# Moving ScalarE's activations by one slot in a state-space layer with two experts

## What was changed

The exponents are doubled in slots 6 and 7 of eight instead of 7 and 0, and none are formed in slots 0 and 1 instead of 1 and 2; the early one of a pair always goes ahead of the slot's projection on TensorE and to the head of the slot on ScalarE. The silu instructions of an octet move from slots 1 and 2 of the next eight to slots 0 and 1, and each pair waits only for its own four tiles. The silu of z moves from slot 18 to 17, softplus from slot 3 to the end of slot 2, and the squares of the gated output from slot 16 to 18. The squares' unused result goes to `y_half` instead of `z_silu`, and the waits follow.

```diff
--- before.py
+++ after.py
@@ -97,7 +97,7 @@
 
 
 
-LEAD = [4, 3, 2, 2, 2, 2, 2, 3]
+LEAD = [3, 2, 2, 2, 2, 2, 3, 4]
 
 
 def decays_of(n):
@@ -1082,9 +1082,6 @@
 
             def heads_and_octets(n, i):
 
-                if n % QH:
-                    for head in early_heads(n, i):
-                        decay_exponents(*head)
                 now = heads_at(n, i)
                 if now and now[0] < PAIRS and now[1] % 2 == 0:
                     scores(*now)
@@ -1113,9 +1110,8 @@
                     quad = quad_at(n, i)
                     if quad:
                         mix_quad(*quad)
-                    if n % QH == 0:
-                        for head in early_heads(n, i):
-                            decay_exponents(*head)
+                    for head in early_heads(n, i):
+                        decay_exponents(*head)
                     if n < XT:
                         project(i, 2 * n)
                         project_za(i, 2 * n)
@@ -1165,9 +1161,8 @@
                 quad = quad_at(n, PAIRS)
                 if quad:
                     mix_quad(*quad)
-                if n % QH == 0:
-                    for head in early_heads(n, PAIRS):
-                        decay_exponents(*head)
+                for head in early_heads(n, PAIRS):
+                    decay_exponents(*head)
                 heads_and_octets(n, PAIRS)
                 if n >= QH:
                     first_up(n - QH)
@@ -1219,7 +1214,7 @@
 
             def silu_pairs(i, q, h):
 
-                act.wait_ge(s_tap0, i * TILES + XT + (q + 1) * QT)
+                act.wait_ge(s_tap0, i * TILES + XT + q * QT + 4 * h + 4)
                 for j in (2 * h, 2 * h + 1):
                     t0 = tile_of(q * QT + 2 * j)
                     v = bc[:, t0:t0 + 2].rearrange("p a b -> p (a b)")
@@ -1235,7 +1230,7 @@
                 if i == 0:
                     act.wait_ge(s_small, 4)
                 else:
-                    act.wait_ge(s_sq, i * 4)
+                    wait_taken(act, "YH1-", i)
                 nc.scalar.activation(z_silu[:].rearrange("p a b -> p (a b)"), z_raw[:].rearrange("p a b -> p (a b)"),
                                      ACT.Silu).then_inc(s_zsilu, 1)
 
@@ -1305,15 +1300,16 @@
                 if not (i == 0):
                     act.wait_ge(s_ln2, i * 9)
                 for c in range(NBC):
-                    nc.scalar.activation(z_silu[:, c], yg[:, c], ACT.Square, accum_out=ss[:, c:c + 1]).then_inc(s_sq, 1)
+                    if c == 2:
+                        act.wait_ge(s_sq, i * 4 + 2)
+                    unused = y_half[:, (c % 2) * DM:(c % 2 + 1) * DM]
+                    nc.scalar.activation(unused, yg[:, c], ACT.Square, accum_out=ss[:, c:c + 1]).then_inc(s_sq, 1)
 
             def one_pass(i):
                 first = i == 0
                 for n in range(SLOTS):
-                    for head in last_heads(n, i) + (early_heads(n, i) if n % QH == 0 else []):
+                    for head in last_heads(n, i) + early_heads(n, i):
                         decays(*head)
-                    if n == 3:
-                        softplus(i)
                     take_octet(n, i)
                     if n == NEXT + 1:
                         take_early_x(i)
@@ -1326,17 +1322,17 @@
                     if n < XT:
                         newest_tap(i, 2 * n)
                     newest_tap(i, seq(n), n)
-                    for head in early_heads(n, i) if n % QH else []:
-                        decays(*head)
-                    if n % QT in (1, 2):
-                        q, h = (n // QT - 1) % QUADS, n % QT - 1
-                        if n > QT or not first:
-                            silu_pairs(i if n > QT else i - 1, q, h)
+                    if n % QT in (0, 1):
+                        q, h = (n // QT - 1) % QUADS, n % QT
+                        if n >= QT or not first:
+                            silu_pairs(i if n >= QT else i - 1, q, h)
                         if n == QT + 1:
                             silu_x(i)
-                        if n == 2 * QT + 2:
+                        if n == 2 * QT + 1:
                             silu_z(i)
-                    if not first and n == 2 * QT:
+                    if n == 2:
+                        softplus(i)
+                    if not first and n == 2 * QT + 2:
                         squares(i - 1)
 
             for c in range(4):
@@ -1346,13 +1342,11 @@
             for i in range(PAIRS):
                 one_pass(i)
             for n in range(LAG):
-                for head in last_heads(n, PAIRS):
+                for head in last_heads(n, PAIRS) + early_heads(n, PAIRS):
                     decays(*head)
                 take_octet(n, PAIRS)
-                if n in (1, 2):
-                    silu_pairs(PAIRS - 1, QUADS - 1, n - 1)
-                for head in early_heads(n, PAIRS):
-                    decays(*head)
+                if n in (0, 1):
+                    silu_pairs(PAIRS - 1, QUADS - 1, n)
                 if n in (4, 6):
 
                     which = (n - 4) // 2
@@ -1648,6 +1642,8 @@
                 dve.wait_ge(s_xadd, i * 4 + 2 * half + 2)
                 if half and body < PAIRS:
                     dve.wait_ge(s_xdec, body * 4 + 4)
+                if not half and i != 0:
+                    dve.wait_ge(s_sq, i * 4)
                 nc.vector.tensor_tensor(y_half[:], p_y[:], xd[:, half], ALU.add).then_inc(s_yhalf, 1)
 
             def take_y_tokens(i, half, body, tag):
```

## What the kernel has to compute

```python
def ssm(u):
    x, B, C, z, A = split(layernorm(u) @ W_in.T)
    A = -softplus(A);  z = z + z_bias
    x, B, C = split(silu(conv_b + causal_conv4(concat(x, B, C))))
    Y_diag = einsum('bclhn,bcshn,bhcls,bcshp->bclhp', C, B, exp(segsum(A)), x)
    Y_off  = C @ (state of the chunk before) * exp(cumsum(A))
    yg = (Y_diag + Y_off + D * x) * silu(z)
    return yg * rsqrt(mean(yg * yg) + 1e-5) * rms_w @ W_out.T
x = u + layernorm(ssm(u))
e = argmax(softmax(layernorm(x) @ Wg.T))      # two experts, gelu and relu
x = x + layernorm(expert_e(layernorm(x)))
```

## The kernel as it stood

| | |
|---|---|
| median of 3 runs | 1280.36 us (1279.25 to 1280.53) |
| profiled execution | 1280.18 us, span 1278.4 us |
| TensorE busy | 1143.3 us (89%) |
| VectorE busy | 1032.6 us (81%) |
| ScalarE busy | 780.6 us (61%) |
| GpSimd busy | 483.8 us (38%) |
| chain that ended last, by engine | PE 48%, ACT 20%, DVE 17%, issue 10% |

### One profiled run, no edit

The page is one execution under the profiler, slowest core; times in us unless marked ns, Lnnn a source line. Parts: engine busy times, 40 slices in busy tenths (PEclk is TensorE's granted clock), DMA queues, the critical chain, the costliest instruction groups (busy, mean ns, idle before and its releaser), DMA issues.

```text
span 1278.4 us, 26461 instructions
## 1 busy us (share of the span) xinstructions
PE 1143.3 (89%) x10320; PEld 891.5 (70%) x10320; DVE 1032.6 (81%) x1910; ACT 780.6 (61%) x1158; POOL 483.8 (38%) x551
## 2 busy tenths in 40 slices
PE   3789989998998899899989998999899889999995
PEld 2566767676776676667666776677667668899994
DVE  5878978888988898888988898899888854776573
ACT  3377567656766666666666666666666762554552
POOL 2032313522261226132613160326032526667756
PEclk9899999999999999999999999999999988999998
DMA  7000000100000001000100010001000031113111
GB/s 236 8 2 3 17 9 3 35 18 9 19 19 17 9 19 31 6 9 19 35 2 9 18 35 6 4 19 35 8 3 18 20 123 34 50 56 94 50 34 50
DMA packets 33035, 38.06 MB, mean 30 GB/s; under 512 B 2676, under 2 KB 31508, under 8 KB 32400
## 3 DMA queue, kind: packets, MB, share of 16 engines
q1 hardware_dynamic: 32480, 35.33, 9.0%
q0 software_dynamic: 432, 1.05, 0.5%
HBM read 28.24 MB, written 9.18 MB: 29 GB/s over the span
## 4 chain that ended last, share of the span: by engine, by line
PE 48%; ACT 20%; DVE 17%; issue 10%; POOL 3%; DMA 1%; SPq 1%; ACTq 0%; POOLq 0%; DVEq 0%
PE p_proj L880 17%; DVE bc L1626 7%; ACT bc L1226 6%; PE p_proj L266 6%; ACT bc L1217 5%; PE p_y L1000 4%; PE p_g L984 3%; ACT L1226 3%; PE p_d L970 3%; PE p_g L266 3%; PE p_t L1058 2%; DVE decay L1632 2%; PE p_t L880 2%; ACT decay L1255 2%; PE p_t L1021 2%
## 5 line engine op out<-in xcount | busy, mean ns | idle before, releaser
L1626 DVE SCALAR_TENSOR_TENSOR bc<-p_proj,cw,bc 128x510 f32<-128x510 f32 (+2 forms) x768 | 562.1, 741 | 120.3 <-ACT bc L1217 113.0
L1393 POOL TENSOR_SCALAR_AFFINE_SELECT decay<-decay 128x512 f32<-128x512 f32 x256 | 165.9, 650 | 625.4 <-ACT decay L1255 625.4
L1217 ACT ACTIVATE bc<-p_proj,cb,cw 128x512 f32<-128x512 f32 x256 | 198.4, 775 | 244.6 <-PE p_proj L880 244.6
L880 PE MATMUL p_proj<-xh_hi,w_hi 128*128 128x512 f32 x544 | 242.4, 446 | 22.9 <-DVE bc L1626 12.8
L880 PE MATMUL p_proj<-xh_hi,w_lo 128*128 128x512 f32 x544 | 217.0, 399 | 0.0
L880 PE MATMUL p_proj<-xh_lo,w_hi 128*128 128x512 f32 x544 | 216.4, 398 | 0.0
L1255 ACT ACTIVATE decay<-p_d 128x512 f32<-128x512 f32 x256 | 151.9, 593 | 72.1 <-PE p_d L970 71.7
L1632 DVE TENSOR_TENSOR decay<-p_g,decay 128x512 f32<-128x512 f32 x256 | 174.4, 682 | 11.0 <-PE p_g L984 10.9
L984 PE MATMUL p_g<-bc 64*128 64x128 f32 x2048 | 153.0, 287 | 16.1 <-DVE decay L1632 15.5
L984 PEld LDWEIGHTS p_g<-bc 64*128 64x128 f32 x2048 | 129.5, 190 | 52.4 <-issue 51.6
L880 PEld LDWEIGHTS p_proj<-xh_hi,w_hi 128*128 128x128 f32 x544 | 103.8, 191 | 68.5 <-DVE bc L1626 23.3
(11 more groups left out here) (168 smaller groups left out, 2084.8 us busy)
## 6 DMA issues: line engine op xcount, KB each, us to landing
bc<-w_tiles SPq DMA_DIRECT2D x4, 1088.0 KB, 11.7
x_in<-u SPq DMA_DIRECT2D x8, 512.0 KB, 3.9
z_raw<-u SPq DMA_DIRECT2D x8, 512.0 KB, 4.3
x_dram<-u_norm SPq DMA_DIRECT2D x8, 512.0 KB, 3.2
x_in<-x_dram SPq DMA_DIRECT2D x8, 512.0 KB, 3.9
bc<-x_dram SPq DMA_DIRECT2D x8, 512.0 KB, 4.9
out<-bc SPq DMA_DIRECT2D x8, 512.0 KB, 3.2
d_mov<-cs_dram SPq DMA_DIRECT2D x64, 12.0 KB
```

The source lines that it names most:

```text
L880: r = nc.tensor.matmul(out, x, y, start=(k == 0 and m == 0), stop=(last and m == 2))
L1217: nc.scalar.activation(dst, p_proj[m % 2][:], ACT.Identity, bias=cb[:, m:m + 1], scale=cw[:, m, TAPS - 1:TAPS]).then_inc(s_tap3, 1)
L1393: pool.affine_select(out=v, in_=v, compare_op=ALU.is_ge, fill=0.0, base=0, pattern=[[0, NBC], [1, P]], channel_multiplier=-1).then_inc(s_m ...
L1626: nc.vector.scalar_tensor_tensor(out=d3[:, :, shift:], in0=src[:, :, :SEQ - shift], scalar=cw[:, m, w:w + 1], in1=d3[:, :, shift:], op0=AL ...
```

## Expected

TensorE was taken as busiest, just ahead of a loop through ScalarE's newest tap and VectorE's three taps. Up to 26 us plus some 10 us made 36 us, halved to 18 us: 1262 us, between 1240 and 1284; faster 0.71.

## Timing with the edit

Slower: a run takes 3.0% more time than it did.

The changed kernel takes 1319.14 us (median of 5 runs, 1315.78 to 1320.99) against 1280.53 us before, measured with it: 1.0299 times, 95% interval 1.0287 to 1.0312. The profiled span went from 1278.4 to 1314.0 us.

The account below looks back on a forecast made before the run.

Parts of the forecast that it names:

- The idle time of the B transposes would go: B transposes on TensorE, waiting for ScalarE's activations: 0.8 us idle in each of 32 octets should go, up to 26 us.
- Half of the gains would be kept: Of 36 us of gains, 18 us kept, since VectorE's taps still wait for ScalarE's newest tap, late by the same load.
- My bad case: TensorE's exponential wait before slot 6's projection costs 1 us in 32 octets, transposes' gain lost in VectorE's loop: about 1295 us; slower 0.18.
- The squares out of the way ahead of the third octet's silu: Moving the squares frees 2.4 us of ScalarE just ahead of the third octet's activation.
- The doubled exponents, no gain and no loss: Exponents sharing one PSUM bank: TensorE's 20.5 us wait shrinks in slot 7, returns in slot 6; net nothing.
- The head of a pass, 1 to 2 us better: Activations, softplus and next exponents start where TensorE has two projections: may spare 1 to 2 us a pass, some 10 us.

## Review

### Why the prediction was wrong

**The main cause.** In each slot TensorE does one projection, ScalarE writes the newest convolution tap from it, and VectorE adds the other taps and so frees the bank for a later projection. The tiles of eight slots are an octet; ScalarE activates them by four silu, in two pairs, and forms the exponentials of the heads with another table in between. The change turns ScalarE's list by one slot against TensorE's, and two pieces of it land in worse places. The silu's table load lands in slot 0 of eight. There TensorE does the mixing matmuls ahead of the projection and then goes straight to the next one, so before the change the newest taps of slots 0 and 1 followed in 1.93 us (in the fourth octet). Now 1.28 us of table load and 2.0 us of silu stand between them: 4.00 us. VectorE's taps come late, and the projection that waits for its bank with them: TensorE's idle time ahead of projections rose from 22.9 to 55.8 us. With the table loaded ahead of the newest tap, and nothing else altered, the changed kernel took 1292.0 instead of 1319.1 us, 27.1 us less; the same edit in the kernel before won only 10.4 us. The squares of the gated output, moved from slot 16 to 18, fill the one slot that had kept the second silu pair apart from the exponential's table load: in slot 20 they gave back 18.7 us, while in the kernel before they cost nothing measurable (1280.0 us, 0.9996). At full clock a pass grew by 2.9 us, some 23 us in eight; by that reckoning the other 14 of 37 us came with TensorE's lower clock.

These two places are not shown to be the whole of it. With both edits at once the changed kernel took 1290.8 us, and the kernel before with the load ahead alone 1270.4 us. At full clock the load ahead wins 1.8 us of a pass in the new place and 1.1 us in the old one, so 0.7 us of the 2.9 us is the load's new place and 1.4 us the squares'; the last 0.8 us is not put down to anything.

**The idle time of the B transposes would go: right.** I forecast up to 26 us less, and it fell from 26.6 to 1.0 us. **Half of the gains would be kept: wrong, and this is the step that failed.** I added up 36 us of gains at the transposes and the head of a pass and halved them, since the newest tap would be "late by the same load, only one slot earlier", as if a slot were worth the same everywhere; the new place of the load had no cost in the sum. Before, the load fell into a slot with the scores (1.16 us) between two projections. In slot 0 there is nothing between the projections, and two slots take 0.6 to 0.8 us longer in three octets of a pass (5.94 us became 6.56 us in the fourth). What TensorE no longer waits at the transposes, 25.6 us, it waits at the projections, 32.9 us more. My bad case (about 1295 us) said this in its second half, that the transposes' gain is lost in VectorE's loop; it hung it on the exponents, which were not the cause.

**The squares out of the way ahead of the third octet's silu: wrong in sign.** I counted the 2.4 us of ScalarE that the old place got back and not what the new one pays. Moved out of slot 16 in the kernel before, they won nothing; in slot 18 they made the stretch to the next newest tap 0.81 us longer, at full clock.

**The doubled exponents, no gain and no loss: right within the whole change.** In slots 5 to 7, where their matmuls moved, the four octets differ by -0.45, -0.35, +0.43 and +0.29 us, in sum -0.08 us a pass, and TensorE waited 21.9 us for the exponential where it had waited 20.5 us. The bad case that I named, the exponents holding up the projection of slot 6, is there: the stretch between the taps of slots 5 and 6 is 0.1 to 0.9 us longer. But that behind slot 7 is shorter, by 0.8 us in three octets, so it was not the cause. Its price of 1 us in 32 octets would also have made some 1312 us and not 1295. And I treated the order of the exponents as a matter of their one bank alone. By itself it made the kernel before 50 us slower (1329.7 us), as it brings the exponential's table load right behind the silu; the silu's move had to repair that first.

**The head of a pass, 1 to 2 us better: right in sign, too large.** The first octet of a full-clock pass is 0.74 us shorter.

**The clock was not in the sum.** Eight passes are 37 us longer; 2.9 us in each at full clock make 23 us. In the profiled executions, passes two to eight have eight stretches of low clock after the change, at about 1.5 us each, and four before it, at 0.3 us each. With the load ahead there are three, with the squares in slot 20 four, with both edits seven. So some 8 of the 27.1 us and 6 of the 18.7 us are fewer low stretches, an estimate; at full clock the two edits shorten a pass by 1.8 and 1.4 us, some 14 us in eight passes and 10 us in seven. With both only one low stretch goes, and so the gains, which nearly add at full clock, do not in total time. What makes the clock fall in one pass and not in another is not settled.

### What to carry to other kernels

Price a table load by the stretch between the two instructions around it that another engine waits for, in the very slot where it will stand: here, at full clock, taking 1.28 us of load out of the way won 0.28 us an octet in a slot with other TensorE work (1.1 us a pass) and 0.45 us in a slot without (1.8 us a pass); in total time, with the clock, it was 10.4 and 27.1 us. Where two functions with different tables alternate in one engine's list, the free slot between them is part of the schedule: in this kernel whatever was moved into it, or an order that closed it, delayed what came behind. And when one engine's list is turned against the others', look at each place it lands in, not only at the wait that it is meant to remove.

### What the runs showed of the hardware

The same work ran with and without a fall of TensorE's clock. With the table loaded ahead, passes two to seven alternate: in one the clock stays at 1.00 and it takes 125.6 us; in the next, 15 us into it, it falls to 0.51 over 3.5 us (the lower level, 1.2 GHz, almost throughout) and the pass takes 127.1 us. Ahead of that TensorE had been busy 9.99 of 12.5 us, and in the pass without a fall 10.36 of 13.0 us, about 80% in both. A low stretch cost 1.5 us there and 0.3 us in the kernel before (124.8 against 124.5 us), so its cost depends on where it falls. With the load ahead it falls into slot 3, which takes 4.87 instead of 3.36 us, and no later slot makes this good; in the kernel before it falls into slot 4, which takes 1.56 us more (5.00 against 3.44), but slots 5 and 6 then take 1.27 us less. The Trainium skill (TensorE: Matmul & The Clock Gate, What's actually happening) says that the gate goes by how busy the engine has recently been; by these busy times alone the two passes are not told apart.

A table load took 1.28 us, and the silu behind it began 0.01 us after its end (377.38 plus 1.28, then 378.67). The Trainium skill (ScalarE: Activation LUTs, What ACT_TABLE_LOAD costs) has the same duration and adds a drain of about 1.38 us to each switch; this trace shows no such pause around these loads.
